# Local attention with normalised probabilities: division moved from VectorE to GpSimd ahead of the product with v, the product made transposed, the order of the work laid anew

**Profile.** The page is one execution under the profiler, slowest core; times in us unless marked ns, Lnnn a source line. Parts: engine busy times, 40 slices in busy tenths (PEclk is TensorE's granted clock), DMA queues, the critical chain, the costliest instruction groups (busy, mean ns, idle before and its releaser), DMA issues.

```text
span 1774.7 us, 44220 instructions
## 1 busy us (share of the span) xinstructions
PE 1586.3 (89%) x15505; PEld 1087.4 (61%) x15505; DVE 1270.3 (72%) x3157; ACT 1231.9 (69%) x3719; POOL 924.4 (52%) x964
## 2 busy tenths in 40 slices
PE   3689997999989999999989999899999999988885
PEld 2356665666666666666666666676666766656563
DVE  3566876768776778668878688767787688765663
ACT  1277766867688677876678676786778766776672
POOL 1663765446563486346665366543864366632441
PEclk9999999999999999999999999999999999999998
DMA  3110101001110010101111011100101011100100
GB/s 113 24 22 8 31 19 32 22 12 27 31 34 11 18 39 16 37 8 25 34 28 23 10 25 34 28 17 16 37 19 34 8 28 28 34 16 14 25 20 12
DMA packets 41762, 45.31 MB, mean 26 GB/s; under 512 B 7586, under 2 KB 26572, under 8 KB 41548
## 3 DMA queue, kind: packets, MB, share of 16 engines
q1 hardware_dynamic: 41548, 42.49, 10.0%
HBM read 8.92 MB, written 4.19 MB: 7 GB/s over the span
## 4 chain that ended last, share of the span: by engine, by line
PE 71%; DVE 14%; ACT 6%; issue 6%; POOL 2%; DMA 0%; SPq 0%; PEldq 0%; PEld 0%; DVEq 0%; ACTq 0%; POOLq 0%
PE pQ L667 11%; PE pO L776 7%; PE pT L763 6%; PE pO L789 6%; PE pS L755 6%; PE pM L654 5%; PE pM L641 5%; PE pM L648 5%; PE pQ L675 5%; PE pT L784 3%; PE pQ L684 2%; PE pQ L693 2%; PE pS L745 2%; ACT probs L925 2%; DVE rs L1062 2%
## 5 line engine op out<-in xcount | busy, mean ns | idle before, releaser
L1242 POOL TENSOR_TENSOR rot<-rot,rs 128x512 f32<-128x512 f32 x256 | 324.5, 1272 | 396.3 <-DVE rs L1062 396.0
L925 ACT ACTIVATE probs<-pS,nmx 128x128 f32<-128x128 f32 x1024 | 362.4, 383 | 5.3 <-DVE nmx L1114 5.0
L1251 POOL TENSOR_TENSOR rot<-rot,rnorm 128x512 f32<-128x512 f32 x256 | 263.9, 1042 | 173.8 <-ACT rnorm L883 172.2
L667 PE MATMUL pQ<-wqkv_s,hT 128*128 128x512 f32 x512 | 265.3, 617 | 11.6 <-ACT hT L835 5.0
L1059 DVE TENSOR_TENSOR rot<-pQ,tab_c 128x512 f32<-128x512 f32 x256 | 175.6, 686 | 76.9 <-ACT sq L877 76.4
L925 ACT ACTIVATION_READ_ACCUMULATOR probs<-pS,nmx 128x1 f32 x1024 | 228.3, 223 | 0.0
L877 ACT ACTIVATE sq<-pQ 128x512 f32<-128x512 f32 x256 | 154.0, 602 | 103.2 <-PE pQ L667 102.5
L835 ACT ACTIVATE probsT<-pT 128x512 f32<-128x512 f32 x256 | 153.2, 599 | 79.7 <-PE pT L763 79.5
L1114 DVE TENSOR_REDUCE nmx<-pS 128x4 f32<-128x512 f32 x256 | 170.8, 685 | 45.3 <-PE pS L755 43.8
L1062 DVE TENSOR_TENSOR rs<-pQ,tab_s 128x256 f32<-128x256 f32 x512 | 191.0, 415 | 0.0
L763 PEld LDWEIGHTS pT<-cst,probs 128*128 128x128 f32 x1024 | 114.4, 141 | 106.7 <-issue 86.2
(11 more groups left out here) (131 smaller groups left out, 3143.4 us busy)
## 6 DMA issues: line engine op xcount, KB each, us to landing
v_even<-v_odd SPq DMA_DIRECT2D x224, 128.0 KB, 2.3
xin<-in_L_attn_x_dram SPq DMA_DIRECT2D x17, 256.0 KB, 3.0
out_dram<-outb SPq DMA_DIRECT2D x16, 256.0 KB, 3.0
wqkv_s<-in_L_ffn_wqkv_dram SPq DMA_DIRECT2D x2, 768.0 KB
cst<-const_dram SPq DMA_DIRECT2D x1, 960.0 KB, 4.6
w_s<-in_L_ffn_w_dram SPq DMA_DIRECT2D x2, 341.0 KB
wo_s<-in_L_ffn_wo_dram SPq DMA_DIRECT2D x2, 256.0 KB
w_s<-in_L_ffn_w_dram SPq DMA_DIRECT2D x4, 64.0 KB
```

The source lines that it names most:

```text
L667: mm(pQ[:, a, :], hT[:, m * P:(m + 1) * P], wqkv_s[:, layer, a * INNER:(a + 1) * INNER], start=True, stop=True).then_inc(s_proj, 1)
L925: last = activation(probs[:, (n - 1) % 2, h, :], pS[:, (n - 1) % 2, h * P:(h + 1) * P], ACT.Exp, bias=nmx[:, (n - 1) % 2, h:h + 1], accum_ ...
L1242: g.tensor_tensor(rot[:, slot, a, :], rot[:, slot, a, :], rs[:, slot, a, :], ALU.add).then_inc(s_rope_add, 1)
L1251: g.tensor_tensor(x, x, scale, ALU.mult).then_inc(s_qk_scale, 1)
```

**Old kernel.**

| | before |
|---|---|
| time, median of 3 runs | 1777.17 us (1776.13 to 1777.63) |
| the profiled execution's own time | 1776.48 us |
| its span | 1774.7 us |
| TensorE (PE) busy | 1586.3 us, 89% |
| VectorE (DVE) busy | 1270.3 us, 72% |
| ScalarE (ACT) busy | 1231.9 us, 69% |
| GpSimd (POOL) busy | 924.4 us, 52% |
| mean granted TensorE clock | 0.993 |

**Computes.**

```python
sim = jnp.einsum('bhwid,bhwjd->bhwij', bq, bk)          # 64 queries x 128 keys per window
mask = (i < j) | (i > j + WINDOW) | (j == -1)
sim = jnp.where(mask, -jnp.finfo(sim.dtype).max, sim)
attn = jax.nn.softmax(sim, axis=-1)
out = jnp.einsum('bhwij,bhwjd->bhwid', attn, bv)
...
o = o.transpose(0, 2, 1, 3).reshape(b, n, INNER)
x = x + o @ wo
```

**Change tried.** The step `o_norm` (VectorE, reciprocal of 128x8 sums and a 128x512 multiplication out of `pO`) and the step `turn_o` (TensorE, four 128x128 transposes) are gone. After each group's exponentials come two new steps: `p_rl`, a reciprocal of 128x4 sums on VectorE, and `p_norm`, an in-place 128x512 multiplication of `probs` by it on GpSimd; `turn_p` waits for `p_norm`. In `pv` the operands change places: v is the stationary operand and the probabilities move, so that the result stands in `pO` with head features on the partitions, and `o_evac` copies it from `pO` to `oT`. The three orders are new permutations.

```diff
@@ -84,12 +84,12 @@
     for m in range(5):
         if m < 4:
             steps += [("scores", z, layer, m)]
-            steps += [(name, z, layer, (m, g)) for g in range(2) for name in ("smax", "exp")]
+            steps += [(name, z, layer, (m, g)) for g in range(2) for name in ("smax", "exp", "p_rl", "p_norm")]
         if m > 0:
-            steps += [(name, z, layer, m - 1) for name in ("turn_o", "o_evac", "wo", "wo_add")]
+            steps += [(name, z, layer, m - 1) for name in ("o_evac", "wo", "wo_add")]
         if m < 4:
             steps += [(name, z, layer, (m, g)) for g in range(2) for name in ("turn_p", "p_evac")]
-            steps += [(name, z, layer, m) for name in ("pv", "o_norm")]
+            steps += [("pv", z, layer, m)]
     return steps
 
 
@@ ORDER, FIRST_ORDER and FINAL_ORDER: new permutations throughout, first rows shown @@
 
 
 ORDER = [
-    0, 394, 1, 395, 396, 286, 397, 2, 398, 401, 5, 288, 3, 399, 287, 4, 290, 405, 402, 291, 11, 6, 292, 406, 7,
-    413, 407, 409, 8, 9, 12, 293, 403, 294, 14, 414, 417, 10, 13, 295, 15, 415, 408, 296, 16, 298, 418, 17, 20,
...
+    321, 0, 426, 318, 427, 1, 428, 2, 429, 430, 5, 320, 433, 319, 3, 322, 4, 9, 6, 431, 434, 437, 432, 438, 14,
...
@@ -376,9 +380,8 @@
         nmx = sb("nmx", [P, 2, 4])
         probs = sb("probs", [P, 2, 4, P])
         probsT = sb("probsT", [P, 2, 4, P])
-        sums = sb("sums", [P, 2, 2, 4])
+        sums = sb("sums", [P, 2, 4])
         rl = sb("rl", [P, 2, 4])
-        o_rows = sb("o_rows", [P, HEADS, DH])
         oT = sb("oT", [P, INNER // P, P])
 
 
...
@@ -756,9 +759,8 @@
                                           start=False, stop=h == 3, skip_group_check=True)
                         last.then_inc(s_scores, 1)
                     elif name == "turn_p":
-                        pe.wait_ge(s_exp, count.nth("exp", n))
+                        pe.wait_ge(s_p_norm, count.nth("p_norm", n))
                         pe.wait_ge(s_p_evac, count.so_far("p_evac"))
-                        pe.wait_ge(s_o_evac, count.so_far("o_evac"))
                         for h in range(4):
                             last = turn(pT[:, h * P:(h + 1) * P], probs[:, (n - 1) % 2, h, :], ident)
                         last.then_inc(s_turn_p, 1)
@@ -770,19 +772,13 @@
                         pe.wait_ge(s_p_evac, count.nth("p_evac", 2 * n))
                         pe.wait_ge(s_wo_add, count.so_far("wo_add"))
                         for c in range(4):
-                            for g in range(2):
-                                for row, values in ((0, v_even[z]), (WIN, v_odd[z])):
-
-                                    last = mm(pO[row:row + WIN, (2 * c + g) * DH:(2 * c + g + 1) * DH],
-                                              probsT[:, g, c, row:row + WIN], values[:, m, 2 * c + g, :],
+                            for row, values in ((0, v_even[z]), (WIN, v_odd[z])):
+                                for g in range(2):
+
+                                    last = mm(pO[g * DH:(g + 1) * DH, c * P + row:c * P + row + WIN],
+                                              values[:, m, 2 * c + g, :], probsT[:, g, c, row:row + WIN],
                                               start=True, stop=True)
                         last.then_inc(s_pv, 1)
-                    elif name == "turn_o":
-                        pe.wait_ge(s_o_norm, count.nth("o_norm", n))
-                        pe.wait_ge(s_p_evac, count.so_far("p_evac"))
-                        for c in range(4):
-                            last = turn(pT[:, c * P:(c + 1) * P], o_rows[:, 2 * c:2 * c + 2, :], ident)
-                        last.then_inc(s_turn_o, 1)
                     elif name == "wo":
                         pe.wait_ge(s_o_evac, count.nth("o_evac", n))
                         for c in range(4):
...
@@ -919,21 +914,21 @@
                     elif name == "exp":
                         act.wait_ge(s_smax, count.nth("smax", n))
                         act.wait_ge(s_turn_p, count.nth("turn_p", n - 2))
-                        act.wait_ge(s_o_norm, count.nth("o_norm", (n + 1) // 2 - 2))
+                        act.wait_ge(s_p_rl, count.nth("p_rl", n - 2))
                         exponentials()
                         for h in range(4):
                             last = activation(probs[:, (n - 1) % 2, h, :], pS[:, (n - 1) % 2, h * P:(h + 1) * P], ACT.Exp,
                                               bias=nmx[:, (n - 1) % 2, h:h + 1],
-                                              accum_out=sums[:, ((n + 1) // 2) % 2, (n - 1) % 2, h:h + 1])
+                                              accum_out=sums[:, (n - 1) % 2, h:h + 1])
                         last.then_inc(s_exp, 1)
                     elif name == "p_evac":
                         act.wait_ge(s_turn_p, count.nth("turn_p", n))
                         act.wait_ge(s_pv, count.nth("pv", (n - 1) // 2))
                         copy(probsT[:, (n - 1) % 2, :, :], pT[:, :].rearrange("p (h t) -> p h t", h=4)).then_inc(s_p_evac, 1)
                     elif name == "o_evac":
-                        act.wait_ge(s_turn_o, count.nth("turn_o", n))
+                        act.wait_ge(s_pv, count.nth("pv", n))
                         act.wait_ge(s_wo, count.nth("wo", n - 1))
-                        copy(oT[:, :, :], pT[:, :].rearrange("p (c t) -> p c t", c=4)).then_inc(s_o_evac, 1)
+                        copy(oT[:, :, :], pO[:, :].rearrange("p (c t) -> p c t", c=4)).then_inc(s_o_evac, 1)
                 act.sem_inc(s_act_chain, CHAIN - count.links)
                 if count.first:
 
...
@@ -1113,14 +1108,10 @@
                         dve.wait_ge(s_scores, count.nth("scores", (n + 1) // 2))
                         v.tensor_reduce(nmx[:, (n - 1) % 2, :], pS[:, (n - 1) % 2, :].rearrange("p (h j) -> p h j", h=4),
                                         AX.X, ALU.max, negate=True).then_inc(s_smax, 1)
-                    elif name == "o_norm":
-                        dve.wait_ge(s_pv, count.nth("pv", n))
-                        dve.wait_ge(s_turn_o, count.nth("turn_o", n - 1))
-                        link(v.reciprocal(rl[:, :, :], sums[:, n % 2, :, :]))
-                        v.tensor_tensor(o_rows[:, :, :].rearrange("p (h g) f -> p h g f", g=2),
-                                        pO[:, :].rearrange("p (h g f) -> p h g f", h=4, g=2),
-                                        rl[:, :, :].rearrange("p g h -> p h g").unsqueeze(3).to_broadcast([P, 4, 2, DH]),
-                                        ALU.mult).then_inc(s_o_norm, 1)
+                    elif name == "p_rl":
+                        dve.wait_ge(s_exp, count.nth("exp", n))
+                        dve.wait_ge(s_p_norm, count.nth("p_norm", n - 2))
+                        v.reciprocal(rl[:, (n - 1) % 2, :], sums[:, (n - 1) % 2, :]).then_inc(s_p_rl, 1)
                     elif name == "wo_add":
                         m = arg
                         dve.wait_ge(s_wo, count.so_far("wo"))
...
@@ -1241,6 +1232,11 @@
                         pool.wait_ge(s_rope, count.nth("rope", n))
                         g.tensor_tensor(rot[:, slot, a, :], rot[:, slot, a, :], rs[:, slot, a, :],
                                         ALU.add).then_inc(s_rope_add, 1)
+                    elif name == "p_norm":
+                        pool.wait_ge(s_p_rl, count.nth("p_rl", n))
+                        pair = probs[:, (n - 1) % 2, :, :]
+                        g.tensor_tensor(pair, pair, rl[:, (n - 1) % 2, :].unsqueeze(2).to_broadcast([P, 4, P]),
+                                        ALU.mult).then_inc(s_p_norm, 1)
                     elif name == "qk_scale":
                         m, a = arg
                         slot = ((n + 1) // 2) % 2
```

More of the change, by code:

```diff
@@ L405, in build @@
         s_qk_scale = semaphore("s_qk_scale")
-        s_turn_o = semaphore("s_turn_o")
         s_ln_affine = semaphore("s_ln_affine")
@@ L414, in build @@
         s_o_evac = semaphore("s_o_evac")
-        s_o_norm = semaphore("s_o_norm")
+        s_p_norm = semaphore("s_p_norm")
+        s_p_rl = semaphore("s_p_rl")
         s_p_evac = semaphore("s_p_evac")
@@ L813, in section @@
                     pe.sem_inc(s_pv, count.rest("pv"))
-                    pe.sem_inc(s_turn_o, count.rest("turn_o"))
                     pe.sem_inc(s_wo, count.rest("wo"))
@@ L1152, in section @@
                     dve.sem_inc(s_smax, count.rest("smax"))
-                    dve.sem_inc(s_o_norm, count.rest("o_norm"))
+                    dve.sem_inc(s_p_rl, count.rest("p_rl"))
                     dve.sem_inc(s_wo_add, count.rest("wo_add"))
@@ L1260, in section @@
                     pool.sem_inc(s_rope_add, count.rest("rope_add"))
+                    pool.sem_inc(s_p_norm, count.rest("p_norm"))
                     pool.sem_inc(s_qk_scale, count.rest("qk_scale"))
```

**After the run.** Faster: a run takes 3.5% less time than it did.

The changed kernel took 1713.72 us (median of 4 runs, 1712.3 to 1714.6) against 1776.65 us of the kernel before measured beside it: a ratio of 0.9646, 95% interval 0.9629 to 0.9662, so 63 us or 3.5% less. The prediction was 1705 us, with a range of 1675 to 1748 us.

A forecast was written before the change was run, and what follows sets the result against it. TensorE was taken to bound the kernel, busy 89% of the span. A gain of 72 us, chosen between bounds of 53 and 93 us, gave 1777 - 72 = 1705 us, range 1675 to 1748 us.

The forecast's parts named there:

- Bound by TensorE: Whole kernel: TensorE is the limit, busy 89% of the span with 71% of the last-ending chain; other engines have room.
- The size of the transposes: Four transposes per block on TensorE: 158 ns each, 81 us for all 512, would go.
- The bounds and the number: Whole kernel: at most 93 us could go, at least 53 us if nothing new waits; 72 us taken between them.
- The wait for the division: TensorE ahead of the dropped transposes: idle for the division, 6.9 us in 1000 us, 12 us over the span, would go.
- The product with v unchanged: Product with v on TensorE: keeps its 128x64 operands and alternation between output partition halves, so its time stays.
- What moves: Other engines: VectorE loses 114 us, gains some 51 us; GpSimd gains 267 us, to about 1190 us; ScalarE stays.
- The price of division ahead of the transposition: Between exponentials and transposition: some 1.3 us for reciprocal and multiplication, plus GpSimd's queue, which the new order is laid for.
- The slack read into the old order: Old order, ahead of the transposition: TensorE waited only 2.7 us in 1000 us for exponentials, so latency could be hidden.
- The strongest way to the other side: Ahead of 256 transposition groups: TensorE waits 0.4 us each for GpSimd's queue, 102 us, about 1790 us; chance of slower 0.06.

**Why the prediction was right, and what its terms were worth.**

The prediction was 1705 us, 72 us less than before, in a range of 1675 to 1748 us. It took the 72 us from the middle between two bounds: 93 us (81 us busy time of the four transposes per block, 12 us idle ahead of them) and 53 us (their 3% of the chain of work that ended last).

**The main cause.** The kernel got 63 us faster, 1776.65 to 1713.72 us, mainly because TensorE, which bounds it, no longer makes four 128x128 transposes per block. With four such transposes put back into the changed kernel and nothing else changed, it took 1763.9 us, and with them in another place 1759.6 us: they are worth 46 to 50 us, about three quarters of the gain.

**Bound by TensorE: right.** The prediction argued from 89% busy and from 71% of the chain on TensorE that work taken from it shortens the kernel while the other engines have room. Added work of 512 transposes moved the time by 46 to 50 us, and 209 us of busy time taken from GpSimd moved it by 0.9 us, within the uncertainty.

**The size of the transposes: the term was too large.** It was taken as 81 us, the busy time of their line in the profile, 158 ns for each of 512. In the changed kernel an added group of 512 transposes again counted 82.9 us by itself, but TensorE's total busy time rose only by 46.0 us and the kernel's time by 46 us. The profile's matmul records overlap, and the busy time of one line counts that overlap as its own. Worked out from the records of the trace before, only 57.1 of the 81.0 us are free of any other matmul's record; that figure could be had before the change. With TensorE's wait for the division taken out of the kernel before, the same figure was 46.5 us, which agrees with what an added group cost. What a group is worth came out at 0.36 to 0.39 us per block where its line says 0.63 us. The Trainium skill, Perfetto Trace Analysis, section Identifying the Most-Contended Engine, warns that TensorE's matmul busy share is not a good measure of how close a kernel is to its limit, because pipelined instructions look smaller in the trace, and advises to look at the weight loads. The page speaks of the whole engine; for one line of this case the matmul records counted too much and the weight loads came nearer: 82.9 us by the added group's matmuls, 54.5 us by its weight loads, 46 us in time.

**The bounds and the number: partly luck.** The 53 us were called the lower bound, but the transposes alone were worth less, 46 to 50 us, and the two terms of the 93 us together were worth 51 to 60 us. That 1705 us came within 9 us of the measured 1713.7 us rests on taking the middle of the two bounds, and on a part of the gain that no term of the prediction names.

**The wait for the division: right in kind.** The prediction took 12 us of idle ahead of the transposition for gone. With that wait alone taken out of the kernel before (the transposition read a constant, the division was still made) it took 1768.8 us against 1775.9 us, so the wait was worth 7 us, 5 to 10 by the interval. In the trace it stood as 15.0 us of idle matmuls and 51.5 us of idle weight loads; neither is its price. Nor did the change make TensorE idle less in all: its time outside its busy time was 188.4 us before and 191.4 us after, since longer waits for ScalarE (42 us before, 76 us after) took the place of waits for VectorE and of idle time without a releaser.

**The product with v unchanged: right.** Its line is busy 147.46 us before and after.

**What moves: nearly right.** GpSimd was forecast at 1190 us busy and came to 1184.3 us. VectorE was forecast 63 us lighter and became 89 us lighter; the short reciprocals took 43 us, not 51 us. ScalarE was to stay and became 11.5 us busier: in the new order it loads its activation tables 16 times more, 102 in place of 86, at 1.28 us each.

**The price of division ahead of the transposition: right, and close to nothing in this order.** The prediction said that the order could hide 1.3 us more between exponentials and transposition. TensorE's matmuls wait 2.9 us for GpSimd's multiplication in the whole kernel, and cutting that multiplication to one column of each head, which leaves the other probabilities undivided, gave 1712.8 us. GpSimd, busy 69%, is not a second limit here.

**The slack read into the old order: wrong.** The prediction gave the order half a sentence. TensorE waited only 2.7 us in 1000 us for the exponentials, and from that the prediction read that the order had slack to hide a latency. The old order had not enough of it: the changed steps in it, with the new ones right behind their exponentials, took 2120.9 us, and with them spread between exponentials and transposition 1966.2 us, both slower than the kernel before. A short wait of TensorE didn't tell what a new wait in VectorE's and GpSimd's lists holds up behind it; in the first of these runs GpSimd stood 608.6 us for the reciprocals. And the new order is laid for this division of work: with the multiplication moved to VectorE at the same place it took 1823.3 us, though the instruction is shorter there (0.69 us against 1.04 us). So the transposes are what was saved, and the order is what let it be saved. The strongest way to the other side that the prediction named, TensorE standing for GpSimd's in-order queue, is real in the old order: TensorE's matmuls waited 99.8 us for the multiplication in the spread version, against 102 us in that forecast. The kernel lost far more than that, 191 us against the one before.

**What stays open.** 46 to 50 us are the transposes and 5 to 10 us the wait for the division; some 3 to 12 us are left. VectorE's busy time, 89 us lighter, and the new order as such are the candidates; no run separates them, and the kernel before was not run in a new order. Whether ScalarE's additional table loads cost time was not tested either. Nor was it shown which parts of the old order had to move: only two placements of the new steps were tried, and other ones may do better.

**What to carry to other kernels.**

Price work that is taken from TensorE by the time in which no other matmul record runs, or by its share of the chain of work that ended last, not by the busy time of its line. Here these gave 57 us and 53 us, the line 81 us, and the runs 46 to 50 us. Where every engine takes its steps from one fixed order, judge a change of dataflow only together with an order laid for it: the same steps took 1714, 1966 and 2121 us in three orders. And don't choose the engine of a step by the length of the instruction alone: in the order laid for GpSimd, the longer instruction there beat the shorter one on VectorE by 110 us.

**What the runs showed of the hardware that was not expected.**

- The same 128x512 in-place multiplication with a broadcast operand takes 0.69 us on VectorE and 1.04 us on GpSimd, a ratio of 1.5. The Trainium skill, GPSIMD Engine Reference, section Engine selection, puts elementwise work on VectorE, with GpSimd about 2x slower for operations of two inputs. The direction agrees; still, in the order laid for GpSimd, the kernel was 110 us faster with the multiplication on the slower engine.
- The granted TensorE clock fell with the gaps: its mean was 0.992 with TensorE busy 89% of the span, 0.957 at 81% and 0.927 at 77%. In the last one, the changed steps in the old order, the same number of TensorE instructions was busy 1637.5 us in place of 1521.4 us, so part of the lost time there goes with the clock; how much is not separated. A stretch of it (window, us, TensorE busy with count, granted clock, DMA share, GB/s):

```profile
210.00:214.00 4.00, 4.00 (x44) 1.00 0.17 37
214.00:218.00 4.00, 1.64 (x4) 0.92 0.07 16
218.00:222.00 4.00, 1.73 (x3) 0.50 0.08 16
222.00:226.00 4.00, 4.00 (x36) 0.50 0.00 0
226.00:230.00 4.00, 4.00 (x45) 0.80 0.01 4
230.00:234.00 4.00, 4.00 (x83) 1.00 0.00 0
```

  TensorE stood still for more than half of the time from 214 to 222 us; the clock went from 1.00 (the 2.4 GHz level) to 0.50 (the 1.2 GHz level), stayed there while TensorE was already busy throughout, and came back between 226 and 230 us. Work behind this gap was thus done at the lower clock.
